# Two buffers instead of one for the f32 exponentials of an attention head, with semaphores by half and parity

### Which function is being tuned?

```python
def attention(x, mask, adj, W_qkv, W_out, b_out):
    q, k, v = split((x @ W_qkv).reshape(B, 512, 8, 3, 64))
    dots = where(m2, einsum('bhid,bhjd->bhij', q, k) * 64 ** -0.5, -big)
    attn = softmax(dots, axis=-1) * 0.33
    attn = attn + 0.33 * where(m2, adj, 0) + 0.33 * exp(-where(m2, adj, big))
    return einsum('bhij,bhjd->bhid', attn, v).reshape(B, 512, 512) @ W_out + b_out

h = maximum(layernorm(x), 0)
x = x + relu((adj @ h) @ kernel) * mask
h = maximum(layernorm(x), 0)
x = x + attention(h, nodemask, adj, W_qkv, W_out, b_out)
```

### Which lines change?

`p_f` gets a dimension of 2 for the parity of the head. The semaphores `p_hi` and `p_lo`, one for each half before, become one for each half and parity, and each wait on them counts the heads of its own parity. The exponential of head h thereby waits for the low part of head h-2. `raw_out` and `raw_k0`, views used in the prologue alone, stay in the part for even heads. No instruction changes its engine or its place in the order.

```diff
-        p_f = sb("p_f", [P, 2, HALF], F32)
+        p_f = sb("p_f", [P, 2, 2, HALF], F32)
...
-        raw_out = p_f[:, 0, :].rearrange("p (t n) -> p t n", t=NT)
-        raw_k0 = p_f[:, 1, 0:KT * D].rearrange("p (t n) -> p t n", t=KT)
+        raw_out = p_f[:, 0, 0, :].rearrange("p (t n) -> p t n", t=NT)
+        raw_k0 = p_f[:, 0, 1, 0:KT * D].rearrange("p (t n) -> p t n", t=KT)
...
-        p_hi = [sem("p_hi0"), sem("p_hi1")]
-        p_lo = [sem("p_lo0"), sem("p_lo1")]
+        p_hi = [[sem(f"p_hi{half}{odd}") for odd in range(2)] for half in range(2)]
+        p_lo = [[sem(f"p_lo{half}{odd}") for odd in range(2)] for half in range(2)]
...
             def attend(b, p, h, half):
-                pe.wait_ge(p_lo[half], HEADS * b + h + 1)
+                pe.wait_ge(p_lo[half][h % 2], HEADS // 2 * b + h // 2 + 1)
...
             def exponentials(b, h, half):
-                wait(act, p_lo[half], HEADS * b + h)
-                nc.scalar.activation(p_f[:, half, :].rearrange("p (k n) -> p k n", k=2), s_ps[:, half],
+                wait(act, p_lo[half][h % 2], HEADS // 2 * b + h // 2)
+                nc.scalar.activation(p_f[:, h % 2, half, :].rearrange("p (k n) -> p k n", k=2), s_ps[:, half],
                                      ACT.Exp, scale=DH ** -0.5).then_inc(s_free[half], 1)
...
             def p_high(b, h, half):
-                nc.scalar.activation(p_s[:, h % 2, half, HI, :], p_f[:, half, :],
-                                     ACT.Copy).then_inc(p_hi[half], 1)
+                nc.scalar.activation(p_s[:, h % 2, half, HI, :], p_f[:, h % 2, half, :],
+                                     ACT.Copy).then_inc(p_hi[half][h % 2], 1)
...
             def p_low(b, h, half):
-                dve.wait_ge(p_hi[half], HEADS * b + h + 1)
-                nc.vector.tensor_tensor(p_s[:, h % 2, half, LO, :], p_f[:, half, :], p_s[:, h % 2, half, HI, :],
-                                        ALU.subtract).then_inc(p_lo[half], 1)
+                dve.wait_ge(p_hi[half][h % 2], HEADS // 2 * b + h // 2 + 1)
+                nc.vector.tensor_tensor(p_s[:, h % 2, half, LO, :], p_f[:, h % 2, half, :], p_s[:, h % 2, half, HI, :],
+                                        ALU.subtract).then_inc(p_lo[half][h % 2], 1)
```

More of the change, by code:

```diff
@@ L1142, in p_high @@
                 dve.wait_ge(s_free[half], s_score(b, h, half) + 1)
-                nc.vector.tensor_copy(p_s[:, h % 2, half, HI, :], p_f[:, half, :]).then_inc(p_hi[half], 1)
+                nc.vector.tensor_copy(p_s[:, h % 2, half, HI, :], p_f[:, h % 2, half, :]).then_inc(p_hi[half][h % 2], 1)
             def p_low(b, h, half):
-                dve.wait_ge(p_hi[half], HEADS * b + h + 1)
-                nc.vector.tensor_tensor(p_s[:, h % 2, half, LO, :], p_f[:, half, :], p_s[:, h % 2, half, HI, :],
-                                        ALU.subtract).then_inc(p_lo[half], 1)
+                dve.wait_ge(p_hi[half][h % 2], HEADS // 2 * b + h // 2 + 1)
+                nc.vector.tensor_tensor(p_s[:, h % 2, half, LO, :], p_f[:, h % 2, half, :], p_s[:, h % 2, half, HI, :],
+                                        ALU.subtract).then_inc(p_lo[half][h % 2], 1)
             def divide(b, h):
@@ L1453, in p_low @@
             def p_low(b, h, half):
-                pool.wait_ge(p_hi[half], HEADS * b + h + 1)
-                nc.gpsimd.tensor_tensor(p_s[:, h % 2, half, LO, :], p_f[:, half, :],
-                                        p_s[:, h % 2, half, HI, :], ALU.subtract).then_inc(p_lo[half], 1)
+                pool.wait_ge(p_hi[half][h % 2], HEADS // 2 * b + h // 2 + 1)
+                nc.gpsimd.tensor_tensor(p_s[:, h % 2, half, LO, :], p_f[:, h % 2, half, :],
+                                        p_s[:, h % 2, half, HI, :], ALU.subtract).then_inc(p_lo[half][h % 2], 1)
             def first():
```

### Where does the old version spend its time?

The page is one execution under the profiler, slowest core; times in us unless marked ns, Lnnn a source line. Parts: engine busy times, 40 slices in busy tenths (PEclk is TensorE's granted clock), DMA queues, the critical chain, the costliest instruction groups (busy, mean ns, idle before and its releaser), DMA issues.

```text
span 1248.1 us, 29014 instructions
## 1 busy us (share of the span) xinstructions
PE 1183.5 (95%) x11804; PEld 696.5 (56%) x11804; DVE 1083.1 (87%) x1813; ACT 823.0 (66%) x1271; POOL 545.5 (44%) x289
## 2 busy tenths in 40 slices
PE   2779999999999999999999999999999999999996
PEld 1425555665555556565565656556565655656555
DVE  6678899898998989899898989989898998989874
ACT  4247667585766758576675866768586675858653
POOL 2122544635354363545435344454535445453521
PEclk9779999999999999999999999999999999999999
DMA  4141222314122241422214142221513233140220
GB/s 168 32 100 35 72 70 77 99 36 121 54 69 73 65 111 36 113 63 70 73 48 128 36 101 68 76 73 36 136 39 87 64 88 80 36 119 19 62 60 18
DMA packets 85989, 90.73 MB, mean 73 GB/s; under 512 B 8674, under 2 KB 77410, under 8 KB 85858
## 3 DMA queue, kind: packets, MB, share of 16 engines
q1 hardware_dynamic: 85858, 88.88, 26.3%
HBM read 29.96 MB, written 8.40 MB: 31 GB/s over the span
## 4 chain that ended last, share of the span: by engine, by line
PE 75%; DVE 11%; ACT 9%; issue 3%; POOL 0%; DMA 0%; SPq 0%; DVEq 0%; ACTq 0%
PE f_ps L414 33%; PE o_ps L414 10%; PE s_ps L530 7%; PE s_ps L532 7%; DVE maxima L1137 6%; PE s_ps L508 4%; ACT p_f L840 4%; PE o_ps L550 4%; PE o_ps L554 4%; PE o_ps L552 4%; ACT h_f L771 2%; ACT p_s L847 2%; PE m_ps L564 2%; DVE vl L1125 2%; ACT hT L779 1%
## 5 line engine op out<-in xcount | busy, mean ns | idle before, releaser
L1455 POOL TENSOR_TENSOR p_s<-p_f,p_s 128x1024 f16<-128x1024 f32 x111 | 256.4, 2310 | 472.2 <-ACT p_s L847 268.1
L1137 DVE TENSOR_REDUCE maxima<-s_ps 128x2 f32<-128x1024 f32 x256 | 306.0, 1216 | 36.2 <-PE s_ps L508 36.2
L840 ACT ACTIVATE p_f<-s_ps 128x1024 f32<-128x1024 f32 x256 | 259.7, 1022 | 96.1 <-PE s_ps L532 72.7
L530 PE MATMUL s_ps<-qa,ka 128*128 128x512 f16 x512 | 195.4, 382 | 15.4 <-ACT p_f L840 11.5
L550 PE MATMUL o_ps<-vh,p_s 128*128 128x65 f16 x2048 | 202.5, 194 | 2.2 <-POOL p_s L1455 1.7
L554 PE MATMUL o_ps<-vh,p_s 128*128 128x65 f16 x2048 | 202.6, 194 | 0.0
L552 PE MATMUL o_ps<-vl,p_s 128*128 128x64 f16 x2048 | 202.3, 192 | 0.0
L550 PEld LDWEIGHTS o_ps<-vh,p_s 128*128 128x128 f16 x2048 | 186.5, 98 | 23.6 <-DVE o_pair L1161 8.1
L532 PE MATMUL s_ps<-qb,km 66*128 66x512 f16 x512 | 194.9, 381 | 0.0
L1147 DVE TENSOR_TENSOR p_s<-p_f,p_s 128x1024 f16<-128x1024 f32 x145 | 179.8, 1241 | 16.1 <-ACT p_s L847 16.0
L552 PEld LDWEIGHTS o_ps<-vl,p_s 128*128 128x128 f16 x2048 | 185.7, 98 | 13.4
(11 more groups left out here) (105 smaller groups left out, 1934.0 us busy)
## 6 DMA issues: line engine op xcount, KB each, us to landing
adj_sb<-in_adj SPq DMA_DIRECT2D x16, 1024.0 KB, 5.2
qa<-slab SPq DMA_DIRECT2D x128, 128.0 KB
ka<-slab SPq DMA_DIRECT2D x128, 128.0 KB
xin<-in_x SPq DMA_DIRECT2D x16, 512.0 KB, 4.0
qb<-slab SPq DMA_DIRECT2D x64, 128.0 KB
km<-slab SPq DMA_DIRECT2D x64, 128.0 KB
out<-x SPq DMA_DIRECT2D x16, 512.0 KB, 2.8
mask_all<-mask_bias_rows SPq DMA_DIRECT2D x16, 128.0 KB, 3.2
```

The costliest lines, as they stand in the source:

```text
L530: nc.tensor.matmul(s_ps[:, half, k, :], ka[:, h, cols], qa[:, h, :], start=True, stop=False)
L840: nc.scalar.activation(p_f[:, half, :].rearrange("p (k n) -> p k n", k=2), s_ps[:, half], ACT.Exp, scale=DH ** -0.5).then_inc(s_free[half], 1)
L1137: nc.vector.reduce_max(maxima[:, h:h + 2, it], s_ps[:, j % 2], AX_X).then_inc(s_free[j % 2], 1)
L1455: nc.gpsimd.tensor_tensor(p_s[:, h % 2, half, LO, :], p_f[:, half, :], p_s[:, h % 2, half, HI, :], ALU.subtract).then_inc(p_lo[half], 1)
```

### What were the times without the change?

| | |
|---|---|
| time, median of 3 | 1246.88 us (1246.24 to 1249.19) |
| the profiled execution | 1249.92 us, its span 1248.1 us |
| granted TensorE clock, mean | 0.986 |
| TensorE (PE) busy | 1183.5 us, 95% of the span |
| VectorE (DVE) busy | 1083.1 us, 87% |
| ScalarE (ACT) busy | 823.0 us, 66% |
| GpSimd (POOL) busy | 545.5 us, 44% |
| chain that ended last, by engine | PE 75%, DVE 11%, ACT 9%, issue 3% |
| exponentials, L840 on ACT | x256, 1022 ns each |
| high part, L847 on ACT / L1143 on DVE | x176, 1054 ns / x80, median 685 ns |
| low part, L1147 on DVE / L1455 on POOL | x145, 1241 ns / x111, 2310 ns |

### What was predicted before the run?

The prediction took TensorE, busy 95% of the span and carrying 75% of the last-ending chain, as the bound. Savings of 15 x 0 + 1 = 1 us from 1246.88 gave 1245.9 us, range 1242.5 to 1248.6.

### What happened to the run time?

Change in run time: -0.18%.

| | |
|---|---|
| time, median of 20 | 1245.80 us (1244.35 to 1248.30) |
| kernel before on the same chip, median of 20 | 1247.55 us (1245.87 to 1251.38) |
| ratio | 0.9982, 95% interval 0.9975 to 0.9989: 2.2 us less (1.4 to 3.1) |
| the plain differences | 1.75 us between the two medians, 2.03 us between the two means |
| the profiled execution | 1246.48 us, its span 1244.7 us |

What follows compares the result with a forecast made beforehand.

Steps and rivals of the forecast that it cites:

- The ceiling of 23 us: ScalarE's idle time ended by the change: 18.6 us on VectorE, 4.5 on GpSimd, 23.1 in all, mostly off the path.
- 15 graphs at 0 us: All graphs but the last: an earlier exponential only lengthens ScalarE's next idle time, so they save 0 us.
- TensorE's own wait for exponentials: TensorE waits 18.2 us in all; the one followed, in head 5, is late because ScalarE is full; gain 0.
- 0.3 us: Mid-run, head 7: matmul L508 starts at 649.78 us, 0.3 us after the exponential's end; six matmuls fill TensorE until then.
- VectorE's next split: Mid-run, behind head 7's exponential: it starts no earlier, since VectorE has 1.65 us of other work at 648.28.
- the rival, in which the wait counts: All graphs: 1.4 us of each reaches TensorE, 22 us saved, 1225 us; faster by over 0.3% had chance 0.10.
- The last graph: No next graph fills TensorE; exponentials wait 0.6 us for the buffer five times, some 2 us, of which 1 counted.
- Nothing to make it slower: Earlier exponentials would have to collide with something; nothing seen beyond a few tenths of a microsecond; slower by over 0.3%: 0.03.

Runs made afterwards that it cites:

- the filled wait: Against the changed kernel: old wait back everywhere, plus five extra TensorE matmuls before head 7's `attend` in the last graph; 1247.85 us, ratio 0.9999 to the kernel before.

### Why was the prediction nearly right, and what it left out?

**Main cause.** The change lets the exponential of a head start before the low part of the head before it has been made. By the ratio it gains 2.2 us (1.4 to 3.1) of 1247.55, all of it, within the intervals, in the last of the 16 graphs. With the freed wait in the last graph alone the ratio was 0.9982 (0.9973 to 0.9992), the same as for the whole change; with it in the first fifteen alone, 1.0007 (0.9995 to 1.0019). With both buffers kept and the old wait put back everywhere it was 1.0006 (0.9997 to 1.0015), so the wait counts and not the buffer's place or the semaphores.

**The number came out better than its parts.** The prediction took 1 us from 1246.88 us, the median of 3 executions, and gave 1245.9; measured were 1245.80 us. But the kernel before has a median of 1247.55 us over 20 executions, and the saving is 2.2 us by the ratio, 1.75 us by the medians. A start that was 0.7 us too low and a saving counted too small cancelled: that the two numbers agree to 0.1 us is luck.

**The ceiling of 23 us is off the path: right.** The prediction put 15 graphs at 0 us, since TensorE and VectorE would be busy until the freed exponential's results were wanted. The distance between middle graphs is 73.36 us before and 73.37 after. Of the 23.1 us that ScalarE no longer waits for the buffer, 19.7 came back as waits for TensorE on its next two kinds of instruction (the split of the keys 64.7 to 73.9 us, the copy of the values 64.1 to 74.6). TensorE's own wait for exponentials, put at no gain, went from 18.2 to 17.7 us.

**The slack was thinner than said.** The prediction read 0.3 us between the end of head 7's exponential and TensorE's next use of its bank. When that exponential was made to start 2.0 us later than in the kernel before, each middle graph grew by 1.86 us and the kernel took 1276.62 us. So only some 0.15 us were left before the exponential's start is paid in full; in that run the matmul started 0.15 us after the exponential's end, which is the other half of the 0.3. The prediction also said that VectorE's next split would start no earlier; it started 0.15 us earlier against its surroundings, and no graph became shorter by it. An estimate that rests on "it ends just in time" was right here by little: beyond that point the rival, in which the wait counts, would have begun to be right.

**The last graph: the place was right, the term too small.** The prediction counted 1 us, half of five waits of 2.1 us in sum, and gave no reason for the half. The traces give 1.25 us (63.97 to 62.72 us from the graph's first exponential to the end of the span), and again 62.72 with the change in this graph alone, 64.07 without it. Of this, 0.9 us is that VectorE's low part of head 7, second half, starts sooner (45.94 us after the graph's first exponential before, 45.04 after), and 0.4 us that it no longer meets GpSimd's low part of the first half, which the prediction did not have. VectorE and GpSimd before, then after:

```profile
1228.51 2.12 POOL L1455 TENSOR_TENSOR p_s<-p_f,p_s 128x1024 f16<-128x1024 f32 x1 [7.51 <-ACT p_s L847]
1230.11 1.60 DVE L1147 TENSOR_TENSOR p_s<-p_f,p_s 128x1024 f16<-128x1024 f32 x1
```

```profile
1224.92 2.13 POOL L1455 TENSOR_TENSOR p_s<-p_f,p_s 128x1024 f16<-128x1024 f32 x1 [7.09 <-ACT p_s L847]
1227.02 1.22 DVE L1147 TENSOR_TENSOR p_s<-p_f,p_s 128x1024 f16<-128x1024 f32 x1
```

**The rest, about 0.8 us, goes with TensorE's clock, which the prediction left out.** Take all executions with the old wait in the last graph against those without it, each with the mean clock that it was granted, over five kernels (the kernel before, the change, and the change with the old wait put back everywhere or in one part of the graphs):

```
                                executions   mean us   clock 0.985 or less   mean us of the others
old wait in the last graph          70       1248.12           24                 1247.23
freed in the last graph             32       1245.97            1                 1245.89
```

The difference of the means is 2.15 us; without the executions at a low clock it is 1.34 us, near the 1.25 us of the traces. The other 0.8 us is that such executions are one in three with the old wait and one in 32 without. With the line drawn at 0.986 the difference is 1.35 us, so it does not hang on the choice of 0.985. The executions come from more than one chip; without the 17 of the kernel before that ran on another chip, beside the filled wait, the first row has 53 with a mean of 1248.08 us, 19 of them at a low clock. The trace of one of them, with all old waits in place, shows what such a fall costs: after 1.74 us of idle TensorE in the last graph the granted clock was at half, 1.2 GHz, for 6.8 us, and the last graph took 66.11 us in place of 64.0. With the change that idle time is 0.77 us.

That idle time of this length brings falls about has support from the run with the late exponential. There TensorE was idle for 1.79 us in each of 15 graphs, and the clock fell to half twice, some 1.5 us behind the end of such a stretch each time; in the six other traces, whose longest idle stretch there is 1.18 us, it never fell between 110 us and the last graph. So the fall follows some of these stretches and not all: the kernel before has one of 1.71 us in its last graph, and in its trace the clock stayed at 1.00. That just this makes the 0.8 us is argued and not shown: five extra matmuls in the idle time left the time at 0.9999 (0.9990 to 1.0007) of the kernel before, where 0.9993 was expected of it, and made the low clocks rarer (1 of 12, for 5 of 17) on too few executions to count as proof. The mean clock also holds the start of the kernel, where the clock rises and falls in every trace; but in the six traces without a fall in the last graph it is 0.986 to 0.989, and 0.984 in the one with it. The Trainium skill, "TensorE: Matmul & The Clock Gate", Part 1, section "What's actually happening", says that the throttled clock is the default and activity releases it; the falls behind idle stretches in the two traces agree with that, the filled wait does not decide it.

**"Nothing to make it slower": right in size.** In the last graph VectorE's low part of head 3, first half, met GpSimd's in both kernels. Started 0.55 us sooner, it took 2.14 us after and 1.60 before, and ended 28.08 us after the graph's first exponential in both: the collision took back the whole lead at this place. The line before:

```profile
1210.66 1.60 DVE L1147 TENSOR_TENSOR p_s<-p_f,p_s 128x1024 f16<-128x1024 f32 x1 [1.15 <-ACT p_s L847]
```

### What carries over to other kernels?

Before a buffer is doubled, follow the freed instruction to its next user and see whether that user has other work until then; a wait on an engine that is busy 66% may be repeated 16 times and be worth nothing. An instruction that ends just in time is no proof of slack: leave room for the handing over, 0.15 us of the 0.3 us here. Look at the last iteration by itself, since no next one fills its gaps: here it held the whole gain that can be measured. The Trainium skill, "Perfetto Trace Analysis", section "Optimization Strategy", takes gaps that repeat on the engine that should be saturated as a hint of too few buffers; here the repeated gap of 1.15 us was on ScalarE, not on TensorE (95% busy), and a buffer for it changed no period, which agrees with that condition.

### What did the runs show of the hardware?

- VectorE's subtraction of two tensors in SBUF takes 1.22 us alone. Started while GpSimd's ran, it ended 1.08 us after GpSimd's had ended, in the kernel before (1230.11 + 1.60 against 1228.51 + 2.12) and after (1207.92 + 2.14 against 1206.85 + 2.13):

```profile
1206.85 2.13 POOL L1455 TENSOR_TENSOR p_s<-p_f,p_s 128x1024 f16<-128x1024 f32 x1 [2.48 <-DVE p_s L1143]
```

```profile
1207.92 2.14 DVE L1147 TENSOR_TENSOR p_s<-p_f,p_s 128x1024 f16<-128x1024 f32 x1 [0.60 <-ACT p_s L847]
```

  The two had overlapped for 0.52 us in the one case and 1.06 us in the other, and each time 1.08 of VectorE's 1.22 us were still to come when GpSimd's ended. So VectorE made almost no headway until GpSimd was through. The Trainium skill, "SBUF — State Buffer", section "Who interferes with whom", says that a VectorE instruction with two SBUF inputs contends with a GpSimd instruction that reads SBUF. These rows agree.

- TensorE's granted clock fell to half behind some idle stretches of 1.7 to 1.8 us and not behind others: of 15 stretches of 1.79 us in the run with the late exponential two were followed by 3.4 us at half, and of the three stretches of 1.71 to 1.74 us that traces of the other kernels with the old wait in the last graph and nothing in its place show, one was followed by 6.8 us at half.

- The stretch from the start to the second graph's first exponential took 151.6 to 155.5 us in six traces (the seventh, 155.9 us, is that of the late exponential, which delays this stretch too), with no relation to what the kernels changed. It was longer where the granted clock from 60 to 110 us was lower: 155.5 us at 0.83 in the kernel before, 153.5 at 0.86 with the change, 151.6 at 0.90 with the change in the last graph alone. In the kernel before the clock was 0.72 from 30 to 60 us and 1.00 from 110 to 1180 us. A difference between two single traces has to be read by stretches: here 2.0 of 3.4 us lay in that start.
